# A decoder's last stage: biases as one-row products, silu from the bank, one VectorE product per half

## The edit

The bias rows are loaded as one partition each. GpSimd scales them once by the weights' inverse scale; TensorE transposes the column 127/gamma_x of each sequence into a row, ScalarE copies it, and the outer product of that row and the bias row opens each of the four banks (GB), in fp32, before the two bf16 products (GV) add to it. So the bank holds (product + bias) over the scale. ScalarE then applies silu straight from the bank with the scale, and VectorE makes scale x bank x gate in one instruction per half. The two VectorE steps gate and value are gone. All four order strings are new, also ahead of the last stage; the warm products of k and l go from 39 to 20.

```diff
-        "j.PT2 j.PT3 i.y j.S3 j.PV2 j.PT4 j.PO0 j.PT5 j.PV3 j.PT6 j.PV4 j.PV5 j.PT7 j.PV6 k.xqT j.PO1 j.PV7 j.PO2 "
-        "k.GV0 k.GV1 k.GV2 j.oT0 k.warm3 j.y k.GV3 k.warm15 l.xqT k.warm2 l.GV0 l.GV1 l.GV2 l.GV3 k.warm4 k.hT0 "
-        "k.warm9 k.hT1 k.y l.warm5 l.hT0 l.hT1 l.warm1 l.y"),
+        "j.PV1 j.PT2 j.PT3 i.y j.S3 j.PV2 j.PT4 j.PT5 j.PO0 j.PV3 j.PV4 j.PT6 j.PV5 j.PT7 j.PO1 k.rT j.PV6 j.PV7 "
+        "k.GB3 j.PO2 k.GB1 k.GB0 k.xqT j.oT0 k.GB2 j.y k.GV0 k.GV1 k.GV2 k.GV3 k.warm7 l.rT k.warm1 l.xqT l.GB1 "
+        "l.GB0 l.GB2 l.GV0 l.GV1 l.GV2 l.GB3 l.GV3 k.warm5 k.hT0 k.hT1 l.warm1 k.y l.warm4 l.hT0 l.warm1 l.hT1 "
+        "l.warm1 l.y"),
...
-        "j.X12 j.X13 j.PT4 j.PT5 j.X14 j.PT6 j.ov1 j.PT7 k.xqT j.ov2 k.gate0 j.oT0 k.gate1 l.xqT k.round0 k.round1 "
-        "l.gate0 k.hT0 l.gate1 k.hT1 l.round0 l.round1 l.hT0 l.hT1"),
+        "j.PT4 j.X12 j.X13 j.PT5 j.X14 j.ov1 j.PT6 j.PT7 k.rT j.ov2 j.oT0 k.xqT k.gate0 k.gate1 l.rT l.xqT l.gate0 "
+        "l.gate1 k.round0 k.round1 k.hT0 k.hT1 l.round0 l.round1 l.hT0 l.hT1"),
...
-        "i.xn j.M7 k.quant0 k.quant1 j.o0 k.quant2 k.quant3 i.ternary8 j.rec1 j.rec2 j.o1 j.o2 k.gate0 k.value0 "
-        "k.gate1 k.hidden0 j.y j.stats j.aggr j.var k.value1 j.xn l.quant0 k.hidden1 l.quant1 l.quant2 l.quant3 "
-        "k.hscale0 k.hscale1 l.gate0 l.gate1 k.round0 l.value0 l.value1 l.hidden0 l.hidden1 k.round1 l.hscale0 "
-        "l.hscale1 k.y k.stats l.round0 k.aggr l.round1 k.var k.xn l.y l.stats l.aggr l.var l.xn"),
+        "k.quant0 j.rec0 k.quant1 j.o0 k.quant2 j.rec1 k.quant3 i.ternary7 j.rec2 j.o1 j.o2 i.ternary8 j.y j.stats "
+        "j.aggr j.var k.hidden0 j.xn l.quant0 l.quant1 l.quant2 l.quant3 k.hidden1 k.hscale0 k.hscale1 l.hidden0 "
+        "l.hidden1 k.round0 k.round1 l.hscale0 l.hscale1 k.y l.round0 l.round1 k.stats k.aggr k.var k.xn l.y "
+        "l.stats l.aggr l.var l.xn"),
...
-        "j.K3 i.var k.residual j.var k.var l.residual l.var"),
+        "h.norm h.Q0 h.Q1 h.vl h.Q2 h.Q3 i.kx g.var i.q i.K0 i.K1 i.K2 i.qT j.kx i.K3 h.var j.q j.K0 k.rows0 j.K1 "
+        "k.rows1 j.K2 j.qT j.K3 i.var k.residual j.var l.residual k.var l.var"),
...
+                def rT_step(s, ph=ph):
+                    pe.wait_ge(sem["quant"], ph.at("quant", s, 3))
+                    for read in front_read(ph, s):
+                        pe.wait_ge(*read)
+                    pe.transpose(front[0:1, 2 * T:3 * T], q1[:, s, 3:4], ident[:, :]).then_inc(sem["r_ps"], 1)
...
+                def GB(s, r, ph=ph):
+
+                    e, q = r // 2, r % 2
+                    pe.wait_ge(rows_scaled, 2)
+                    pe.wait_ge(sem["r_sb"], ph.at("r_sb", s))
+                    if s == 0:
+                        pe.wait_ge(sem["pT_sb"], cross1.at("pT_sb", NB - 1))
+                    else:
+                        name = "h_ready" if e else "silu"
+                        pe.wait_ge(sem[name], ph.at(name, s - 1, q))
+                    pe.matmul(bank[r][:, :], inv_scale[0:1, s, :], bit_rows[e][:, q * 512:(q + 1) * 512],
+                              start=True, stop=False)
...
                     for c in range(DC):
                         mm = pe.matmul(bank[r][:, :], xqT[:, s, c, :],
                                        w_bit[e][:, c * F + q * 512:c * F + (q + 1) * 512],
-                                       start=(c == 0), stop=(c == DC - 1))
+                                       start=False, stop=(c == DC - 1))
                     mm.then_inc(sem["gv_ps"], 1)
...
+                def rT_step(s, ph=ph):
+                    act.wait_ge(sem["r_ps"], ph.at("r_ps", s))
+                    nc.scalar.copy(inv_scale[0:1, s, :], front[0:1, 2 * T:3 * T]).then_inc(sem["r_sb"], 1)
...
                 def gate(s, q, ph=ph):
-                    act.wait_ge(sem["gpre"], ph.at("gpre", s, q))
-                    nc.scalar.activation(g_act[s][:, q * 512:(q + 1) * 512], g_pre[s][:, q * 512:(q + 1) * 512],
-                                         ACT.Silu).then_inc(sem["silu"], 1)
+                    act.wait_ge(sem["quant"], ph.at("quant", s, 6))
+                    act.wait_ge(sem["gv_ps"], ph.at("gv_ps", s, q))
+                    nc.scalar.activation(g_act[s][:, q * 512:(q + 1) * 512], bank[q][:, :], ACT.Silu,
+                                         scale=q1[:, s, 4:5]).then_inc(sem["silu"], 1)
...
-                def gate(s, q, ph=ph):
+                def hidden(s, q, ph=ph):
+
                     cols = slice(q * 512, (q + 1) * 512)
                     dve.wait_ge(sem["quant"], ph.at("quant", s))
-                    dve.wait_ge(sem["gv_ps"], ph.at("gv_ps", s, q))
-                    V.scalar_tensor_tensor(out=g_pre[s][:, cols], in0=bank[q][:, :], scalar=q1[:, s, 4:5],
-                                           in1=w["bit_bg"][:, cols], op0=ALU.mult, op1=ALU.add).then_inc(sem["gpre"], 1)
-
-                def value(s, q, ph=ph):
-                    cols = slice(q * 512, (q + 1) * 512)
+                    dve.wait_ge(sem["silu"], ph.at("silu", s, q))
                     dve.wait_ge(sem["gv_ps"], ph.at("gv_ps", s, 2 + q))
-                    V.scalar_tensor_tensor(out=val[s][:, cols], in0=bank[2 + q][:, :], scalar=q1[:, s, 5:6],
-                                           in1=w["bit_bv"][:, cols], op0=ALU.mult, op1=ALU.add).then_inc(sem["val"], 1)
-
-                def hidden(s, q, ph=ph):
-
-                    cols = slice(q * 512, (q + 1) * 512)
-                    dve.wait_ge(sem["silu"], ph.at("silu", s, q))
-                    dve.wait_ge(sem["val"], ph.at("val", s, q))
-                    V.tensor_tensor(hid[s][:, cols], g_act[s][:, cols], val[s][:, cols],
-                                    ALU.mult).then_inc(sem["h_ready"], 1)
+                    V.scalar_tensor_tensor(out=hid[s][:, cols], in0=bank[2 + q][:, :], scalar=q1[:, s, 5:6],
+                                           in1=g_act[s][:, cols], op0=ALU.mult, op1=ALU.mult).then_inc(sem["h_ready"], 1)
...
+                def scale_rows(s, e, ph=ph):
+                    if e == 0:
+                        pool.wait_ge(weights_in[ph.index], weight_count[ph.index])
+                        pool.wait_ge(wsum, 2)
+                    P.tensor_tensor(bit_rows[e], bit_rows[e], gamma[0:1, 1, e:e + 1].to_broadcast([1, F]),
+                                    ALU.mult).then_inc(rows_scaled, 1)
```

More of the change, by code:

```diff
@@ L87 @@
         "a.warm11 a.xT a.warm3 a.qk a.warm4 a.qkT a.warm4 a.v a.S0 b.xT a.warm2 b.qk a.S1 a.PT0 b.qkT a.PT1 a.PV0 "
[14 rows of a table removed]
-    "ACT": (
[13 rows of a table removed]
-    "DVE": (
[6 rows of a table removed]
-        "e.var f.zT e.xn f.W0 g.down g.norm f.W1 f.D0 g.Q0 g.Q1 f.A f.D1 g.R0 g.Q2 f.y f.stats f.aggr f.var g.Q3 "
[8 rows of a table removed]
-        "l.hscale1 k.y k.stats l.round0 k.aggr l.round1 k.var k.xn l.y l.stats l.aggr l.var l.xn"),
[15 rows of a table added]
+    "ACT": (
[13 rows of a table added]
+    "DVE": (
[5 rows of a table added]
+        "d.y d.stats d.aggr d.var e.zT d.xn e.W0 e.W1 e.D0 e.D1 f.ru0 e.A f.ru1 f.ru2 f.ru3 f.zT f.ru4 e.y e.stats "
+        "e.aggr e.var e.xn g.down g.norm f.W0 f.W1 f.D0 g.Q0 g.Q1 f.A f.D1 g.R0 g.Q2 f.y f.stats f.aggr f.var g.Q3 "
[8 rows of a table added]
+        "l.stats l.aggr l.var l.xn"),
     "POOL": (
-        "a.K0 a.v a.K1 b.K0 b.v c.kx b.K1 c.K0 c.K1 a.var c.qT c.q c.K2 c.K3 d.kx d.K0 b.var d.qT d.K1 d.K2 d.K3 "
-        "d.q c.var e.xT d.var f.xT e.D0 e.D1 e.var g.down g.norm f.D0 g.Q0 f.D1 g.Q1 g.Q2 f.var g.vl g.Q3 h.down "
-        "h.norm h.Q0 h.vl h.Q1 h.Q2 i.kx h.Q3 g.var i.q i.K0 i.K1 i.K2 j.kx i.qT i.K3 h.var j.qT j.q j.K0 j.K1 j.K2 "
-        "j.K3 i.var k.residual j.var k.var l.residual l.var"),
+        "a.K0 a.v a.K1 b.K0 c.kx b.K1 c.K0 b.v a.var c.qT c.q c.K1 c.K2 c.K3 d.kx b.var d.qT d.K0 d.K1 d.K2 d.K3 "
+        "d.q c.var e.xT d.var f.xT e.D0 e.D1 e.var g.down g.norm f.D0 g.Q0 f.D1 g.Q1 g.vl g.Q2 f.var g.Q3 h.down "
+        "h.norm h.Q0 h.Q1 h.vl h.Q2 h.Q3 i.kx g.var i.q i.K0 i.K1 i.K2 i.qT j.kx i.K3 h.var j.q j.K0 k.rows0 j.K1 "
+        "k.rows1 j.K2 j.qT j.K3 i.var k.residual j.var l.residual k.var l.var"),
 }
@@ L192, in build_decoder @@
         if ph.kind == "bit":
-            ph.signals(quant=8, xqT_ps=1, xqT_sb=1, gv_ps=4, gpre=2, silu=2, val=2, h_ready=2, hquant=5,
+            ph.signals(quant=8, xqT_ps=1, xqT_sb=1, gv_ps=4, silu=2, h_ready=2, r_ps=1, r_sb=1, hquant=5,
                        h_round=2, hq_ready=2, hT_ps=2, hT_sb=2)
@@ L329, in build_decoder @@
         g_act = [kd[s][:, F:2 * F] for s in range(NB)]
-        val = [kd[s][:, 2 * F:3 * F] for s in range(NB)]
         hid = [kd[s][:, 3 * F:4 * F] for s in range(NB)]
@@ L350, in build_decoder @@
             w[name] = raw[:, 2 * F * i:2 * F * (i + 1)]
-        w["bit_bg"] = w_vo[:, 0:4, :].rearrange("p h c -> p (h c)")
-        w["bit_bv"] = w_vo[:, 4:8, :].rearrange("p h c -> p (h c)")
+        w["bit_bg"] = w_vo[0:1, 0:4, :].rearrange("p h c -> p (h c)")
```

(23 more changed lines are left out.)

## What the kernel has to compute

```python
def bit_linear(x, w, b):
    gamma_x = clip(max(abs(x), axis=-1), 1e-05)
    scale_x = 127.0 / gamma_x
    x_dq = clip(round(x * scale_x), -128.0, 127.0) / scale_x
    gamma_w = clip(mean(abs(w)), 1e-05)
    w_dq = clip(round(w / gamma_w), -1.0, 1.0) * gamma_w
    return einsum('bsd,hd->bsh', x_dq, w_dq) + b
gate = silu(bit_linear(x, gate_w, gate_b))      # 256 -> 1024
val = bit_linear(x, val_w, val_b)               # 256 -> 1024
return bit_linear(gate * val, out_w, out_b)     # 1024 -> 256
```

## Where the time went without the edit

| what | value |
|---|---|
| time before | 211.82 us (median of 3 runs) |
| the profiled execution's own time | 210.67 us |
| span of its slowest core (core 4) | 208.8 us |
| spans of the cores | 207.6 to 208.8 us |
| PE busy | 189.8 us, 91% |
| VectorE (DVE) busy | 148.6 us, 71% |
| ScalarE (ACT) busy | 124.6 us, 60% |
| GpSimd (POOL) busy | 63.3 us, 30% |

### Profiler output for the unedited kernel

One profiled execution on the slowest core, in us unless ns is written; L12 is line 12 of the kernel. 1 busy time (PEld: TensorE's weight loads), 2 busy tenths in 40 slices (PEclk: granted clock), 3 DMA queues, 4 the chain that ended last, 5 costly groups with the idle time before them and its releaser, 6 DMA issues.

```text
span 208.8 us, 4218 instructions; the slowest of 8 cores (207.6 to 208.8 us)
## 1 busy us (share of the span) xinstructions
PE 189.8 (91%) x1459; PEld 139.3 (67%) x1468; DVE 148.6 (71%) x392; ACT 124.6 (60%) x305; POOL 63.3 (30%) x91
## 2 busy tenths in 40 slices
PE   8699989999999999799969897999999999988981
PEld 8455554477755689588858797797876645457760
DVE  0098477683486926872777979896698769999983
ACT  2047776687788936415688483645384979870550
POOL 6031373337102003401427524404706270201021
PEclk9999999999999999999999999999999999999999
DMA  3979999960050059500000000000006300000001
GB/s 58 278 179 298 323 314 258 276 181 3 9 191 5 2 143 279 185 0 3 0 0 0 0 3 2 3 0 2 0 3 120 106 3 0 2 5 0 0 3 50
DMA packets 9365, 17.17 MB, mean 82 GB/s; under 512 B 4256, under 2 KB 6560, under 8 KB 8320
## 3 DMA queue, kind: packets, MB, share of 16 engines
q1 hardware_dynamic: 9344, 16.90, 28.6%
HBM read 16.63 MB, written 0.26 MB: 81 GB/s over the span
## 4 chain that ended last, share of the span: by engine, by line
PE 67%; DVE 16%; issue 6%; ACT 4%; DMA 3%; POOL 2%; SPq 0%; POOLq 0%; DVEq 0%; ACTq 0%
PE bank L582 9%; PE bank L575 9%; PE bank L655 6%; PE bank L610 4%; PE bank L541 4%; PE bank L715 4%; PE bank L748 3%; DVE kdiag L1079 3%; DMA w_self<-in_self_qkv 3%; PE bank L600 3%; PE bank L673 2%; PE bank L486 2%; PE bank L555 2%; PE bank L726 2%; PE bank L717 2%
## 5 line engine op out<-in xcount | busy, mean ns | idle before, releaser
L1085 DVE TENSOR_REDUCE row_max<-bank 128x4 f32<-128x512 f32 x48 | 31.7, 682 | 10.9 <-PE bank L575 10.2
L869 ACT ACTIVATE probs<-bank,row_max 128x128 f32<-128x128 f32 x112 | 33.6, 376 | 6.6 <-DVE row_max L1085 5.6
L876 ACT COPY probsT<-bank 128x512 f32<-128x512 f32 x48 | 27.9, 595 | 12.4 <-PE bank L582 10.9
L582 PE MATMUL bank<-ident,probs 128*128 128x128 f32 x192 | 28.7, 279 | 0.3 <-ACT probs L861 0.2
L1425 POOL TENSOR_TENSOR rs<-var,minus_half 128x1 f32<-128x1 f32 x12 | 7.2, 599 | 65.2 <-DVE var L1169 65.2
L582 PEld LDWEIGHTS bank<-ident,probs 128*128 128x128 f32 x192 | 21.4, 142 | 7.8 <-ACT probs L861 3.6
L575 PE MATMUL bank<-kdiag,qkT 64*128 64x512 f32 x80 | 22.6, 641 | 0.1
L465 PE MATMUL bank<-ones 128*128 128x128 f32 x126 | 17.8, 294 | 1.0 <-POOL ones L1356 1.0
L465 PEld LDWEIGHTS bank<-ones 128*128 128x128 f32 x126 | 16.7, 208 | 1.8 <-POOL ones L1356 1.0
L1410 POOL TENSOR_TENSOR kdiag<-qkT,cross_mask 128x512 f32<-128x512 f32 x16 | 16.3, 1042 | 2.0 <-ACT qkT L827 2.0
L1094 DVE TENSOR_TENSOR probs<-bank,row_max 128x512 f32<-128x512 f32 x20 | 13.7, 686 | 1.7 <-PE bank L582 0.8
(11 more groups left out here) (207 smaller groups left out, 395.6 us busy)
## 6 DMA issues: line engine op xcount, KB each, us to landing
raw<-in_lat_o SPq DMA_DIRECT2D x1, 2048.0 KB, 20.1
w_lora_w<-in_lora_w SPq DMA_DIRECT2D x1, 1280.0 KB, 20.2
raw<-in_lat_kv SPq DMA_DIRECT2D x1, 1024.0 KB, 9.1
w_lora_w<-in_lat_q SPq DMA_DIRECT2D x1, 1024.0 KB, 13.3
w_lora_w<-in_lora_w SPq DMA_DIRECT2D x1, 1024.0 KB, 6.1
raw<-in_bit_gate SPq DMA_DIRECT2D x1, 1024.0 KB, 7.7
raw<-in_bit_val SPq DMA_DIRECT2D x1, 1024.0 KB, 10.4
raw<-in_bit_out SPq DMA_DIRECT2D x1, 1024.0 KB, 14.0
```

Source lines behind the costliest of these rows:

```text
L582: mm = pe.transpose(s_bank(ph, s, g)[:, j * T:(j + 1) * T], probs[:, g % 2, j, :], ident[:, :])
L869: nc.scalar.activation(probs[:, g % 2, j, :], s_bank(ph, s, g)[:, j * T:(j + 1) * T], ACT.Exp, bias=row_max[:, slot(ph, s, g), j:j + 1]).t ...
L876: nc.scalar.copy(probsT[:, g % 2, :, :].rearrange("p h t -> p (h t)"), s_bank(ph, s, g)[:, :]).then_inc(sem["pT_sb"], 1)
L1085: V.tensor_reduce(row_max[:, slot(ph, s, g), :], s_bank(ph, s, g)[:, :].rearrange("p (h t) -> p h t", h=HG), AX_X, ALU.max, negate=True).t ...
```

## Measured

Change in run time: +5.3%.

The changed kernel takes 223.17 us (median of 4 runs, 222.69 to 223.63) against 211.86 us for the kernel before in the same job: a ratio of 1.0533, 95% interval 1.0505 to 1.056, or 11.3 us slower. The profiled execution took 222.69 us; its two slowest cores span 220.0 and 220.2 us. The mean granted TensorE clock, 0.994 to 1.0 on the cores before, is 0.956 to 0.977 after. The time is lost in the last stage, and there in TensorE.

A forecast was written before the change was run, and what follows sets the result against it. VectorE was taken to set the end before, then mostly to wait for TensorE. Last stage +1.9, GpSimd scalings +0.5 and new orders -1.0 us sum to +1.4 us: 213.2 us forecast, range 209.8 to 215.4 us.

The forecast's parts named there:

- the price of a bias product: Last stage, TensorE: each one-row fp32 product 512 columns wide was estimated at 0.9 us, eight of them, lying on the path.
- What bounds the stage: Last 26 us: VectorE sets the end before the change; afterwards its saving is mostly spent waiting for TensorE.
- The saving on VectorE: Last stage: two biased evictions and one product per half become one eviction, saving 5.7 us over four halves.
- The path at full clock: Last stage on TensorE: added bias products delay the work, putting the last rounding near 204.2 us, 1.9 us late.
- the first step: Fifth layer's attention: bias products ahead of y delay it by 1.5 us, from 187.7 to near 189.2 us.
- The earlier orders: Ahead of the last stage: new orders give back about 1 us, as TensorE has idle time in the middle stages.
- GpSimd's scalings of the two bias rows: Between diagonal blocks of 1.04 us each on GpSimd: row scalings may delay two score products by 0.5 us.
- the terms ahead of the last stage: Before the last stage: new orders give back 1.0 us and GpSimd's row scalings add 0.5 us.
- no rival that was weighed: Strongest rival: one-row products cost about half, or earlier orders give 2 to 3 us; then 210.0 us; faster: chance 0.31.

## Looking back

### Why the prediction was wrong

The main cause of the measured outcome (223.17 us, 11.3 us more than before): the eight bias products use one row of the array each, and while TensorE ran them its granted clock fell from 2.4 to 1.2 GHz, although it was busy all the time. In the slowest core the clock was at 0.50 from 187 to 193 us and from 201 to 210 us, and TensorE's work in these stretches took up to twice as long.

The step of the prediction that failed is the price of a bias product: it was put at 0.9 us, read from a product over 128 rows at full clock, and the clock was taken to stay there. What the lower clock costs had no term in the sum, and the runs showed 8.9 us for it. With the same products in the same places contracting 128 rows (zeros in 127 of them) the clock stayed at 1.00 and the kernel took 213.58 us, a ratio of 1.0113 instead of 1.0533. The difference of the ratios, 0.042, is about 8.9 us of the 11.3 us (the ratios are compared, as the kernel before took 211.13 us beside that run and 211.86 us beside the change). The kernel before, changed only in that the warm products of its last stage contract one row, fell to half clock too and took 218.94 us (ratio 1.0331), which shows the effect apart from this change. The other 2.4 us or so are what the change costs at full clock.

Point by point:

- What bounds the stage. The prediction said that VectorE sets the end before and mostly waits for TensorE after; this held. From 190 to 200 us VectorE is busy for 9.69 us before and for 5.56 us after, and with 128-row bias products, at full clock, for 6.40 us.
- The saving on VectorE, forecast at 5.7 us. The profile shows 148.6 us of busy time before and 144.3 us after, 4.3 us less. Busy time counts overlapping instructions once, which is a part of the difference: two neighbouring evictions of 0.75 us stand together at 1.40 us. Little of it could reach the end: with the bias products left out altogether, everything else of the change in place, the kernel took 210.62 us against 211.13 us, 0.5 us less.
- The price of one bias product, forecast at 0.9 us "although only one row is contracted". At full clock this is right: three in a row took 2.80 us over 128 rows, and the first one-row product took 1.12 us where the one of 128 rows took 1.13 us. But this is the step that failed: the row count does not change how long a product takes at full clock, yet the granted clock fell with one row and held with 128. In the change the later ones took up to 2.07 us, and the neighbours were stretched as well: the output product of the cross attention 2.08 us instead of 1.03 us.
- The path at full clock. The prediction followed the products through the stage: y of the fifth layer out of TensorE near 189.2 us, the second sequence's first gate product near 196.4 us, its value products done near 199.0 us, the last rounding near 204.2 us. On the slowest core of the kernel with 128-row bias products these are 188.42, 196.63, 199.38 and 204.47 us (the last rounding starts at 204.04 us and takes 0.43 us). So the first step was 0.8 us too long: the bias products ahead of y were forecast to delay it by 1.5 us, and in the mean of the eight cores it left 0.8 us later than before. From the second sequence's gate product on the forecast agrees within 0.4 us; that two steps of it were off in opposite directions is luck in part. At full clock the path would have been about right; the kernel did not run at full clock.
- The earlier orders, forecast to give back 1.0 us. They gave nothing that can be seen: the last transpose of the fifth layer's attention output starts at 183.46 us in the mean of the eight cores before, and at 183.89 us with the bias products left out. This is 0.4 us later, where the forecast said 1 us earlier; counted from the first layer norm, whose start differs between executions (30.67 and 30.34 us in the mean), it is 0.8 us later. The forecast had no row behind it; idle time in the middle stages is not a gain by itself. This step had the wrong sign.
- GpSimd's scalings of the two bias rows, forecast to delay two score products of the fifth layer by 0.5 us. They took 1.88 us each, among masked blocks of the attention's keys that take 1.04 us each and that those score products wait for. How much of the 0.4 us is theirs was not separated.
- Taken together, +1.4 us was forecast and 2.4 us is what the full-clock kernel shows (0.0113 x 211.13 us, by its interval 1.7 to 3.1 us); the terms ahead of the last stage, -1.0 and +0.5 us, came out as about +0.4 us together, which is most of that difference. The missing 8.9 us had no term at all. The range ended at 215.4 us, as no rival that was weighed let the clock fall.

The trace of the kernel before could hardly have shown this: its clock is 1.00 in this stage on every core until its last products are done, and none of its large groups of products uses fewer than 64 rows. It does hold 39 full-row warm products in this stage. The change cuts them to 20 and adds the bias products, and the forecast did not ask what either does to the clock.

The Trainium skill, "TensorE: Matmul & The Clock Gate", section "Terms", describes the gate as a block that watches how busy TensorE is. By this the clock should have held, as TensorE is busy for 1.00 us of each microsecond from 185 to 188 us in the changed kernel; its trace disagrees, with a granted clock that goes from 1.00 to 0.70 and 0.50 in them, and the measurement decides: busy with one row is not busy in that sense. The same page, section "Why this matters for your kernels", has a single product of 32 rows take the same time as one of 128 rows; the trace agrees for one row at full clock, 1.12 against 1.13 us.

### What to carry to other kernels

A bias put on TensorE as a one-row outer product removes work from VectorE, but here such products did not hold the clock: look at the granted clock of the stretch around them, not at TensorE's busy share. If the place is needed, let the products contract all 128 rows with zeros in the stationary tile, which adds one fill at the start and nothing to their own time (here it gave back 8.9 us). The same holds for warm products: over 128 rows they held the clock, over one row they did not. Row counts between 1 and 128 were not measured for either. Even with the clock held, the change took 2.4 us more than the kernel before. So before moving work from one engine to another, find what the receiving engine costs on the path: here eight products of 0.93 us cost about 3.0 us of the end, and all that the rest of the change was worth without them was 0.5 us.

### What the runs showed of the hardware

- One-row fp32 products 512 columns wide let the granted clock fall from 1.00 to 0.50 while TensorE's busy share is 1.00 (185 to 188 us in the changed kernel); the same products over 128 rows, 127 of them zeros in the stationary tile, do not (1.00 on all cores from 180 to 208 us). One-row products 128 columns wide, in the place of the warm products of the kernel before, let it fall as well (0.99 to 0.50 at 192 us). So zeros in 127 stationary rows were enough. The moving rows held other data, left from an earlier stage; both zero was not tried.
- The fall does not come each time: in the changed kernel the second sequence's four one-row products lowered the clock on seven cores, and on core 4 it was 1.00 from 198 to 214 us.
- The clock also fell where TensorE had stood partly idle: with the bias products left out, that of core 0 fell to 0.51 in the microsecond from 186 us, behind two in which TensorE was busy for 0.44 and 0.83 us. On six cores with the same work it held.
- Full-row products bring the clock back on one core and not on another: on the slowest core of the changed kernel it rose in the stretch from 193 us, behind 2.08 us of the output product and within the bf16 products. In the kernel before with one-row warm products, 3.59 us of bf16 products over 128 rows, followed by one-row products, left it at 0.50 on cores 3 and 5; on the six others it was at 0.94 to 1.00 near 198 us.
- The fall is not at the same place of the work on all cores: on core 0 of the changed kernel the clock was 0.99 from 186 to 188 us, on core 4 0.76, with the same bias products begun at 186.25 and 186.01 us. The runs of the change spread over 0.9 us, those of before in the same job over 0.15 us; but the 13 runs of before in the later job spread over 1.5 us, so nothing follows from this.
